# DLRM interaction tower: the split of a unit's second Z tile in the middle of the Gram burst that precedes the tower's products

### What does this kernel compute?

```python
def reference(dense_ctx, ids, tbl_0, ..., tbl_26, W_top1, b_top1, W_top2, b_top2, W_top3):
    e = jnp.stack([tbl_0[ids[:, 0]], ..., tbl_26[ids[:, 26]]], axis=1)      # 2048 x 27 x 128
    inter = jnp.einsum('bnd,bmd->bnm', e, e)
    i, j = jnp.triu_indices(27, k=1)
    z = inter[:, i, j]                                                       # 2048 x 351
    h = jnp.concatenate([z, dense_ctx], axis=1)                              # 2048 x 367
    h = jnp.maximum(h @ W_top1 + b_top1, 0.0)                                # 512
    h = jnp.maximum(h @ W_top2 + b_top2, 0.0)                                # 256
    return h @ W_top3                                                        # 2048 x 1
```

### What does the change do?

`gs_split(t)` is the Gram burst of tile t with S(t-1) behind its first four G steps of eight, in place of behind the whole burst. It is used for the burst at the head of units 2 to 7, and for the burst of tile 14 near the end of the list. What each step does, and all waits between engines, stay as they are.

```diff
         gs = lambda t: [("G", t, s) for s in range(GS)] + [("W", t)]
+
+        gs_split = lambda t: [("G", t, s) for s in range(GS // 2)] + [("S", t - 1)] + gs(t)[GS // 2:]
@@
             cut = 3 if i == 1 else 2
-            steps += gs(2 * i - 2)
+            steps += gs_split(2 * i - 2) if i > 1 else gs(0)
 
             r = 0.95 if i == 1 else 0.3
             a = [(0.0, 1.0, os(i, range(cut))), (0.05, 0.8, tr(2 * i - 1)), (r, r + 0.01, [("R", 2 * i - 2)])]
             if i == 1:
                 a.append((0.2, 1.1, [("V", n) for n in range(2, NW)]))
             else:
-                steps += [("S", 2 * i - 3)]
                 a.append((0.02, 0.98, ms(i - 2)))
             steps += spread(*a)
@@
         last = TILES - 1
-        steps += gs(last - 1) + [("S", last - 2)]
+        steps += gs_split(last - 1)
         steps += spread((0.0, 1.0, ms(UNITS - 2)), (0.05, 1.0, tr(last)), (0.3, 0.31, [("R", last - 1)]))
```

### What does the profiler show before the change?

The page is one execution under the profiler, slowest core; times in us unless marked ns, Lnnn a source line. Parts: engine busy times, 40 slices in busy tenths (PEclk is TensorE's granted clock), DMA queues, the critical chain, the costliest instruction groups (busy, mean ns, idle before and its releaser), DMA issues.

```text
span 430.3 us, 8386 instructions
## 1 busy us (share of the span) xinstructions
PE 377.0 (88%) x3232; PEld 368.2 (86%) x3232; DVE 207.5 (48%) x458; ACT 195.0 (45%) x433; POOL 293.3 (68%) x280
## 2 busy tenths in 40 slices
PE   0585999978999899998999899989999899979637
PEld 0575999978999899998999899989999899979636
DVE  1798556633548152834457243834467253801102
ACT  2353445444543555345443554445433555345513
POOL 4888768777777777777777777777767776870000
PEclk9999899999999999999999999999999999998969
DMA  8997356444345452534445342635345343413020
GB/s 202 247 237 182 97 130 154 98 109 97 93 102 124 90 119 77 126 98 92 103 99 130 81 109 75 144 80 113 93 95 125 79 105 85 91 51 70 13 47 2
DMA packets 80430, 45.87 MB, mean 107 GB/s; under 512 B 62781, under 2 KB 69301, under 8 KB 80390
## 3 DMA queue, kind: packets, MB, share of 16 engines
q1 hardware_dynamic: 64184, 16.78, 19.1%
q0 software_dynamic: 8704, 17.84, 16.9%
q10 hardware_dynamic: 7502, 10.70, 9.9%
HBM read 38.37 MB, written 6.93 MB: 105 GB/s over the span
## 4 chain that ended last, share of the span: by engine, by line
PE 77%; issue 9%; DMA 6%; POOL 3%; DVE 2%; ACT 1%; SPq 0%; ACTq 0%; POOLq 0%
PE psO L399 32%; PE psG L412 23%; PE psM L418 16%; PE psT L384 6%; DMA big<-in_tbl 5%; POOL E L368 3%; DVE onehot L481 1%; DMA E<-in_tbl,ids_sb 1%; DVE low L467 1%; ACT high L549 1%; SPq L281 0%; ACT hidden L601 0%; DVE Zs L501 0%; DVE Zs L494 0%; ACT big L577 0%
## 5 line engine op out<-in xcount | busy, mean ns | idle before, releaser
L368 POOL DMA_INDIRECT E<-in_tbl,ids_sb x272 | 292.4, 1075 | 94.0 <-issue 82.2
L399 PE MATMUL psO<-onehot,high 125*128 125x256 f32 x704 | 184.1, 296 | 21.6 <-DVE onehot L481 21.6
L481 DVE TENSOR_SCALAR onehot<-index,numberf 125x512 fp32r<-125x512 int32 x352 | 163.7, 504 | 65.3 <-PE psO L399 63.3
L399 PE MATMUL psO<-onehot,low 125*128 125x256 f32 x704 | 175.9, 285 | 0.0
L399 PEld LDWEIGHTS psO<-onehot,high 125*128 125x128 f32 x704 | 135.9, 193 | 23.6 <-DVE onehot L481 23.4
L399 PEld LDWEIGHTS psO<-onehot,low 125*128 125x128 f32 x704 | 136.4, 194 | 0.0
L412 PE MATMUL psG<-big 128*108 128x108 f32 x1024 | 105.0, 263 | 6.3 <-issue 5.5
L412 PEld LDWEIGHTS psG<-big 128*108 128x108 f32 x1024 | 102.3, 174 | 8.8 <-issue 7.7
L590 ACT COPY big<-psG 108x432 f32<-108x432 f32 x128 | 66.4, 518 | 40.6 <-PE psG L412 39.2
L418 PE MATMUL psM<-Zs,W_sb 128*128 128x256 f32 (+2 forms) x336 | 50.4, 298 | 21.6 <-issue 18.7
L562 ACT COPY big<-psT 128x384 f32<-128x384 f32 (+1 forms) x80 | 42.0, 525 | 55.3 <-PE psT L384 54.1
(11 more groups left out here) (20 smaller groups left out, 48.4 us busy)
## 6 DMA issues: line engine op xcount, KB each, us to landing
index<-in_ids_o ACTq DMA_DIRECT2D x40, 256.0 KB
spread_rows<-big SPq DMA_DIRECT2D x62, 84.5 KB
E<-in_tbl,ids_sb POOLq DMA_INDIRECT x272, 2.7
big<-in_tbl SPq DMA_DIRECT2D x6, 448.0 KB
big<-in_tbl SPq DMA_DIRECT2D x4, 560.0 KB
Z<-spread_rows SPq DMA_DIRECT2D x16, 128.0 KB
spread_rows<-big SPq DMA_DIRECT2D x62, 21.1 KB
Z<-spread_rows SPq DMA_DIRECT2D x16, 47.5 KB
```

What stands on the lines that cost most here:

```text
L368: pool.indirect_dma_start(E[:, n % ER, :], None, tables[GATHERED[f]], bass.IndirectOffsetOnAxis(ap=ids_sb[:, t, f:f + 1], axis=0),).then_i ...
L399: last = pe.matmul(psO[kk % 2][:, a * UB:(a + 1) * UB], part[:, chunk, :], onehot[n % OR][:, a, :], start=(c == 0 and a == 0 and part is h ...
L481: dve.tensor_scalar(onehot[n % OR][:], index[kk % IR][0:VR, :, :], numbers[:, c:c + 1], None, ALU.is_equal).then_inc(onehot_ready, 1)
```

### How long did it take before?

| | before |
|---|---|
| time, median of 3 runs | 430.63 us (430.33 to 432.38) |
| time of the profiled execution | 432.16 us |
| span of the profiled execution | 430.3 us |
| TensorE matmul, busy | 377.0 us (88%) |
| VectorE, busy | 207.5 us (48%) |
| ScalarE, busy | 195.0 us (45%) |
| GpSimd, busy | 293.3 us (68%) |
| granted clock of TensorE, mean | 0.98 |

### Did it help?

The kernel with the change took 418.54 us (median of 4 runs, 417.45 to 419.35) beside 431.33 us for the kernel before (median of 4, 430.33 to 432.38). The two medians differ by 12.8 us.

A forecast was written before the change was run, and what follows sets the result against it. TensorE was taken to set the end. Removing six waits of 1.33 us and one of 1.82 us (9.8 us), with 0.4 us given back, made 430.6 - 9.8 + 0.4, about 421.2 us, between 419.2 and 424.2 us.

The forecast's parts named there:

- no other engine takes its place: Whole kernel: with TensorE's waits gone, products and steps O only move up together, and no other engine sets the end.
- named it from the timeline: Head of units from the third on: ScalarE's cast (0.60 us), VectorE's subtraction (0.63 us), then the product starts right behind.
- The sum: Whole kernel: 430.6 - 9.8 + 0.4, about 421.2 us.
- The six waits: Head of each unit from the third on, before the tower's first product: six TensorE waits of 1.33 us go.
- push ScalarE's next copy back: Inside the Gram burst: the 0.60 us cast delays ScalarE's next copy 0.2 to 0.3 us; 0.1 us a burst allowed.
- took Z as landed: Middle of the Gram burst: Z, issued for loading at 181.10 us, nine us earlier, is taken as already there.
- The strongest way to no gain: Gram burst: late Z moves the 1.3 us wait inside; about 431 or 433 us; chance 0.03 within 0.5%, 0.02 slower.
- 1.82 us was put in: Behind tile 14's burst, where no step O stands between: one TensorE wait of 1.82 us goes.

### Why was the prediction right, and what it left out?

The prediction said that the change takes away TensorE's wait for the split of Z at the head of six units and behind tile 14's burst, and that no other engine takes its place. The first part is what happened; the second held in the units and not quite at the end, where one short new wait came up. The kernel went from 431.33 to 418.54 us, a ratio of 0.9719 (0.9689 to 0.9748), and the main cause is the wait of 1.33 us in front of the tower's first product in each of six units: from the burst at the head of unit 2 to tile 14's burst the trace shows 287.10 us before and 277.98 us after, 9.12 of the 13.0 us by which the spans differ.

Three runs set this cause apart. With the new place in the units alone, the kernel took 421.32 us, 9.20 us less in the units by its trace. With it at tile 14's burst alone, it took 428.92 us and the units kept their 1.33 us. And with the split left behind the burst, but the tower's steps started later, so that TensorE had other work during the split, the kernel took 425.5 us and the period fell from 47.83 to 46.5 us in the three units that did not wait for gathers. So it was not the place of the cast among ScalarE's copies that cost time; it was a chain of a cast (0.60 us) and a subtraction (0.63 us) with too little TensorE work beside it, one step O (four matmuls).

In five of the six units the wait has no named releaser in the chain ("issue"). The prediction named it from the timeline: cast, subtraction and product stood end to start. The runs bear this out, and in unit 2 the trace before names it: there TensorE's wait of 1.39 us ended with VectorE's subtraction.

The sum was too small: 9.8 us taken away and 0.4 us given back, so 421.2 us with a range from 419.2 to 424.2 us; the measured 418.54 us lies 0.7 us below that range. By steps:

- The six waits were put at 1.33 us each, 8.0 us in all. They were worth 1.52 us each, 9.1 us. This is the term that was mis-sized. The idle time in a row begins at the end of the last matmul, 0.28 us after its start, while matmuls that follow each other start 0.12 us apart; so 0.16 us of lost time is not in the row. Before, the first products of the tower also took 1.15 us to the next step O, where they take 1.07 us after: 0.08 us more. Of the sum of these, 0.07 us a unit goes back in the burst, which grew from 6.59 to 6.66 us; that leaves 1.50 us, and the six units gained between 1.50 and 1.55 us each.
- The Trainium skill, page "TensorE: Matmul & The Clock Gate", sections "Single matmul latency" and "Back-to-back issue gap", has the two apart: at the full clock a single bf16 matmul of N columns lasts (398 + N)/2.4 ns, and the next can start, weight loads left aside, N/2.4 + 2.5 ns after it. By it, as an estimate, 256 columns give 273 and 109 ns; the trace has 0.28 and 0.12 us, which is near both, though the profile models the ends of matmuls, so that only the 0.12 us from start to start is a reading of its own.
- The prediction had the cast push ScalarE's next copy back by 0.2 to 0.3 us and cost TensorE up to 0.1 us a burst. The copy came 0.06 us late, the burst grew by 0.07 us. The cast overlaps the end of the copy before it and the start of the copy behind it by some 0.1 us each, so that it needs only 0.4 us of its own, beside 0.34 us of idle time.
- The Trainium skill, page "ScalarE: Activation LUTs", section "What ACT_TABLE_LOAD costs", says that ACTIVATE instructions that follow each other overlap by about 93 ns. The trace agrees: two ACTIVATEs of the tower overlap by 0.09 us (196.86 + 0.47 - 197.24, before), and the cast and its two copies by 0.10 and 0.11 us.
- The prediction took Z as landed by the middle of the burst, and it had landed: ScalarE's cast starts at once, in all six units. The strongest way to no gain that it named, a Z that lands late in the burst, did not come about there.
- Behind tile 14's burst, 1.82 us was put in; the tower's first product came 1.98 us earlier. Part of it, 0.43 us, came back in tile 15's burst, since the split of tile 14 stands ahead of that burst's copies and its Z now landed only at about 387.2 us, when two of the eight steps were done. The prediction looked for no wait there.
- 1.56 us of the difference of the two traces is the granted clock of TensorE, which the prediction did not look at: in the trace before it was at the lower level (0.50, 1.2 GHz) for most of the time between 387 and 391 us, behind the wait of 1.82 us, and the tower's products there took 12.45 us, in the trace after 10.89 us. This is no fixed part of the gain. With the new place in the units alone the wait of 1.82 us stood, and the products took 10.89 us at a clock of 1.00; and with 14 products without use run in that wait, which kept TensorE busy, the kernel took 430.37 us beside 430.63 us (ratio 0.9982, 0.9955 to 1.001). Without the clock's share the traces account for 9.12 + 1.98 - 0.43 = 10.7 us, just under the measured interval of 10.9 to 13.4 us. Runs with the same mean granted clock differ by about as much: at 0.984 the kernel before has a mean of 428.95 us (four of 19 runs) and the kernel after 418.24 us (three of four), 10.7 us less. So the rest of the measured 12.1 us may well be that the runs after met a higher clock more often, and not the change; four runs do not settle whether the change had a part in that.
- The remaining 0.29 us (the start) and 0.48 us (the last tower, part of which runs at half the clock in every trace) lie in stretches that the change does not touch.

### What carries over to other kernels?

Where a short chain through two other engines stands right in front of TensorE's next work, look for the earliest place at which its input is there and at which those engines idle; or give TensorE other work beside the chain. Both took the wait away here; the first cost 0.07 us a burst, while the second brought waits for gathers in three of the six units. Count such a wait from start to start of matmuls in a run with and without it, or add to the idle time the matmul's length less the distance of two starts; here that added 0.16 us to the 1.33 us of each unit. After a wait is gone, look at the next place where the same data are awaited: here tile 15's burst, which now stands behind the load of tile 14's Z.

### What did the runs show of the hardware that was not expected?

A wait of 1.82 us, behind tile 14's burst and with TensorE busy before it, was followed by a stretch at half the clock (a granted clock of 0.50, 1.2 GHz) in two traces, those of the kernel before and of the order with the tower's steps later, and by none in a third, that of the new place in the units alone; the three traces in which TensorE stood still there for at most 0.13 us show none. Two of three beside none of three suggests that the standing still matters, and doesn't show it. The cost where it occurs was nearly the same both times: 12.45 and 12.48 us in place of 10.89 us for the same products. The waits of 1.33 to 1.39 us in the units, each with TensorE busy before and after, were not followed by one: from 90 to 387 us of the trace before, which holds all six, the granted clock is 1.00.

The Trainium skill, page "TensorE: Matmul & The Clock Gate", section "Part 1: The HAM clock gate (the "warmup" mystery)", says that the clock follows how busy TensorE has recently been and that the same kernel has more or fewer slow matmuls from run to run. The runs agree with the second: 19 executions of the kernel before had mean granted clocks between 0.972 and 0.984, and the slower ones took longer (means of 432.3 and 428.95 us at the two ends). The first is not tested here: which waits are followed by the lower clock stays open.
